# The stencil in float32r parts, the attention residual transposed straight from x1T, and a new order of the pipelined work

### What is the reference?

```python
def stage0(x, t):            # conditioned MLP block
    out = silu(scale * layer_norm2d(x) + shift) @ W_in + b_in
    out = silu(scale * layer_norm2d(out) + shift) @ W_out + b_out
    return out + x
def stage1(src):             # attention, 16 heads of 16, with a bias of 16 x 256 x 256 per batch
    x = ln(src) * (1 + scale) + shift            # this is x1
    ctx = softmax(where(mask, -inf, q @ k.T / 4 + bias)) @ v
    x = x + (ctx @ Wo + bo)                      # the residual
    return x + gelu2((ln(x) * g2 + beta2) @ W1 + b1) @ W2 + b2
def stage2(x):               # one of eight experts per batch
    r = gelu(x @ Wi[e] + bi[e]) @ Wo[e] + bo[e] + x
    return ln(r) * gamma[e] + beta[e]
def stage3(f):               # finite differences along both axes
    df = -(grad(A0*f, 0) + grad(A1*f, 1)) \
         + 0.5 * (grad2(B0*f, 0) + grad2(B1*f, 1) + grad(grad(B2*f, 1), 0) + grad(grad(B2*f, 0), 1))
    return maximum(f + df * dt, 0)
```

### What does the change do?

The stencil's matrices become float32r. Each of its two moving operands is split into a float32r copy (made by ScalarE) and the remainder (a subtraction on VectorE), and both parts are multiplied: sixteen float32r matmuls in place of eight float32 ones. ScalarE converts firstT and secondT once at the start. The residual leaves `projection` and becomes a function of its own, four transposes (is_transpose) of x1T into the projection's bank, issued before the next batch's x1T is written; x1T_kept and its copy go. The order of the work in all five bodies is written anew, the loop now beginning behind the stencil, and some banks are exchanged.

```diff
-        firstT, secondT = sb("firstT", [CH, SEQ]), sb("secondT", [CH, SEQ])
+        firstT, secondT = sb("firstT", [CH, SEQ], f32r), sb("secondT", [CH, SEQ], f32r)
+        first_parts, second_parts = sb("first_parts", [2, CH, DIM], f32r), sb("second_parts", [2, CH, DIM], f32r)
-        x1T, x1T_kept_sb = sb("x1T", [CH, SEQ]), sb("x1T_kept", [CH, SEQ])
+        x1T = sb("x1T", [CH, SEQ])
...
+        def residual(pe, dst):
+
+            for r in range(CH):
+                for c in range(CH):
+                    last = pe.matmul(dst[:, r, c * P:(c + 1) * P], x1T[:, c, r * P:(r + 1) * P], ident[:, :], is_transpose=True,
+                                     start=r == 0 and c == 0, stop=False, skip_group_check=True)
+            return last
+
         def projection(pe, dst):
 
             for r in range(CH):
                 for g in range(HALVES):
-                    last = pe.matmul(dst[:, r, :], attnT[:, g, r * P:(r + 1) * P], w_o[:, g, :], start=g == 0, stop=g == HALVES - 1)
-                    if g == 0:
-                        for c in range(CH):
-                            pe.matmul(dst[:, r, c * P:(c + 1) * P], x1T_kept_sb[:, c, r * P:(r + 1) * P], ident[:, :], start=False, stop=False)
+                    last = pe.matmul(dst[:, r, :], attnT[:, g, r * P:(r + 1) * P], w_o[:, g, :], start=False, stop=g == HALVES - 1, skip_group_check=True)
             return last
 
         def stencil(pe, dst):
 
+            terms = [(m, t, k) for k in range(CH) for m, t in ((firstT, first_parts), (secondT, second_parts))]
             for r in range(CH):
-                for k in range(CH):
-                    pe.matmul(dst[:, r, :], firstT[:, k, r * P:(r + 1) * P], diff[:, 0, k, :], start=k == 0, stop=False)
-                    last = pe.matmul(dst[:, r, :], secondT[:, k, r * P:(r + 1) * P], prod[:, 2, k, :], start=False, stop=k == CH - 1)
+                for n, (m, t, k) in enumerate(terms):
+                    for a in range(2):
+                        last = pe.matmul(dst[:, r, :], m[:, k, r * P:(r + 1) * P], t[:, a, k, :], start=n == 0 and a == 0, stop=n == 3 and a == 1)
             return last
...
# tensor_body, behind the next batch's statistics
+            if tail is not None:
+                residual(pe, G[2])
...
# tensor_body: what now stands between the second inverse_rows and the projection, and behind it
+                inverse_rows(pe, 1).then_inc(inv_rows_done, 1)
+                settle(pe, inv_ready, 2)
             if attention is not None:
                 pe.wait_ge(k_ready, 1)
                 pe.wait_ge(q_ready, 1)
                 scores(pe, 0).then_inc(scores_done, 1)
-                settle(pe, k_ready, 1)
-            if tail is not None:
-                pe.wait_ge(probsT_ready, 4)
-                values(pe, 3)
-                settle(pe, probsT_ready, 4)
-                pe.wait_ge(inv_ready, 1)
-                inverse_rows(pe, 1).then_inc(inv_rows_done, 1)
-                settle(pe, inv_ready, 1)
-            if front is not None:
-                pe.wait_ge(act1_ready, 1)
-            if attention is not None:
-                pe.wait_ge(q_ready, 2)
-            if front is not None:
-                feature_major(pe, G[0], w_in, gate).then_inc(mm1_done, 1)
...
             if tail is not None:
                 pe.wait_ge(attnT_ready, 2)
                 projection(pe, G[2]).then_inc(proj_done, 1)
...
+                pe.wait_ge(k_ready, 2)
+            if front is not None:
+                pe.wait_ge(act1_ready, 1)
+                feature_major(pe, G[0], w_in, gate).then_inc(mm1_done, 1)
...
# tensor_body, at its end, and at the start of the next pass
+            if last is not None:
+                pe.wait_ge(second_parts_ready, 1)
+                stencil(pe, G[2]).then_inc(stencil_done, 1)
+                settle(pe, second_parts_ready, 1)
...
             if last is not None:
                 pe.wait_ge(x3_ready, 1)
                 transposes(pe, G[1], x3).then_inc(x3T_done, 1)
...
# scalar_body
-                act.activation(x1T_kept_sb[:, :, :], x1T[:, :, :], ACT.Copy)
+                act.activation(first_parts[:, 0, :, :], diff[:, 0, :, :], ACT.Copy).then_inc(first_high_ready, 1)
+                act.activation(second_parts[:, 0, :, :], prod[:, 2, :, :], ACT.Copy).then_inc(second_high_ready, 1)
...
# vector_body
+                dve.tensor_tensor(out=first_parts[:, 1, :, :], in0=diff[:, 0, :, :], in1=first_parts[:, 0, :, :], op=ALU.subtract)
+                dve.tensor_tensor(out=second_parts[:, 1, :, :], in0=prod[:, 2, :, :], in1=second_parts[:, 0, :, :], op=ALU.subtract).then_inc(second_parts_ready, 1)
```

More of the change, by code:

```diff
@@ L129, in build_program @@
         grids = [hidden[:, 4:6, :], hidden[:, 6:8, :], res[:, :, :], x2[:, :, :], xn2[:, :, :]]
+        s_first, s_second = hidden[:, 0:2, :], hidden[:, 2:4, :]
         ang = field[:, :, :].rearrange("p c (a n) -> p (c a) n", n=BATCHES)
@@ L160, in build_program @@
[L160 to L163, removed]
@@ L395, in sync_body @@
         def sync_body(sp, front, attention, tail, last):
+            if tail is not None:
+                sp.wait_ge(bias_free1, 1)
+                sp.dma_start(bias[:, 1, :, :, :], side("fside", tail, 3)).then_inc(bias_loaded3, 16)
+                settle(sp, bias_free1, 1)
             if attention is not None:
@@ L419, in sync_body @@
                 settle(sp, x_free, 1)
-            if last is not None:
-                sp.wait_ge(ex2_free, 1)
-            if tail is not None:
[L423 to L426, removed]
+            if front is not None:
+                sp.dma_start(mask_u8[:, :, :], chunked("mask", front)).then_inc(mask_loaded, 16)
             if tail is not None:
@@ L448, in sync_body @@
             if attention is not None:
-                sp.wait_ge(bias_free1, 1)
-                sp.dma_start(bias[:, 1, :, :, :], side("fside", attention, 3)).then_inc(bias_loaded3, 16)
-                settle(sp, bias_free1, 1)
+                sp.wait_ge(bias_free0, 1)
+                sp.dma_start(bias[:, 0, :, :, :], side("fside", attention, 2)).then_inc(bias_loaded2, 16)
+                settle(sp, bias_free0, 1)
+            if tail is not None:
+                one = expert_of(sp, tail)
+                sp.dma_start(w_ex1[:, :, :], d["L2_cond_Wi"][one, :, :].rearrange("a (c p) n -> p (a c) n", p=P)).then_inc(ex1_loaded, 16)
+                one = expert_of(sp, tail)
+                sp.dma_start(w_ex2[:, :, :], d["L2_cond_Wo"][one, :, :].rearrange("a (c p) n -> p (a c) n", p=P)).then_inc(ex2_loaded, 16)
             if last is not None:
@@ L460, in tensor_body @@
             if last is not None:
[L461 to L493, removed]
+                pe.wait_ge(x3_ready, 1)
+                transposes(pe, G[1], x3).then_inc(x3T_done, 1)
+                settle(pe, x3_ready, 1)
             if tail is not None:
@@ L499, in tensor_body @@
             if last is not None:
-                pe.wait_ge(x3_ready, 1)
-                transposes(pe, G[1], x3).then_inc(x3T_done, 1)
-                settle(pe, x3_ready, 1)
+                pe.wait_ge(ex1_loaded, 16)
+                pe.wait_ge(x3T_ready, 1)
+                hidden_part(pe, G[0], w_ex1, x3T, 0).then_inc(ex1_done, 1)
+                settle(pe, x3T_ready, 1)
+                settle(pe, ex1_loaded, 16)
             if tail is not None:
@@ L576, in tensor_body @@
                 values(pe, 2)
-                pe.wait_ge(probsT_ready, 4)
+            if attention is not None:
+                pe.wait_ge(x1T_ready, 1)
+                feature_major(pe, G[0], w_k, x1T).then_inc(k_done, 1)
+                settle(pe, x1T_ready, 1)
+            if last is not None:
+                pe.wait_ge(ex2_read, 1)
+            if attention is not None:
+                feature_major(pe, G[1], w_q, x1T).then_inc(q_done, 1)
+            if last is not None:
+                settle(pe, ex2_read, 1)
+            if tail is not None:
+                pe.wait_ge(probsT_ready, 4)
+                values(pe, 3)
+                settle(pe, probsT_ready, 4)
+                pe.wait_ge(inv_ready, 2)
+                inverse_rows(pe, 1).then_inc(inv_rows_done, 1)
+                settle(pe, inv_ready, 2)
             if attention is not None:
@@ L605, in tensor_body @@
                 transposes(pe, ST[0], probs[:, 0, :, :]).then_inc(probsT_done, 1)
+                pe.wait_ge(k_ready, 2)
+            if front is not None:
+                pe.wait_ge(act1_ready, 1)
+                feature_major(pe, G[0], w_in, gate).then_inc(mm1_done, 1)
+                settle(pe, act1_ready, 1)
+            if attention is not None:
+                settle(pe, k_ready, 2)
+            if tail is not None:
+                pe.wait_ge(proj_read, 1)
+            if attention is not None:
+                row_major(pe, G[2], x1T, w_v).then_inc(v_done, 1)
+            if tail is not None:
+                settle(pe, proj_read, 1)
+            if attention is not None:
```

(256 more changed lines are left out.)

575 lines of the change are left out of this document (172 added, 403 removed).

### What did one profiled run look like?

How to read it: one execution, slowest core, us unless ns; L and a number is a source line. 1 busy time by engine, 2 the same in 40 slices (tenths; PEclk the granted TensorE clock), 3 DMA queues, 4 the chain that set the end, 5 groups by cost and what they waited for, 6 DMA issues and landing times.

```text
span 2134.2 us, 43070 instructions
## 1 busy us (share of the span) xinstructions
PE 2016.0 (94%) x13272; PEld 1639.2 (77%) x13272; DVE 1387.4 (65%) x4453; ACT 1364.3 (64%) x3651; POOL 1418.0 (66%) x1194
## 2 busy tenths in 40 slices
PE   4699999999999999999999999999999999999986
PEld 4478777887777787877788777778787778787764
DVE  3767666667767666767666766766776766676541
ACT  1576666667666667666666666666766666666651
POOL 0557766677766677776667776667777666777643
PEclk9899999999999999999999999999999999999998
DMA  5243333333343333333233333332333323333310
GB/s 195 102 147 122 132 122 99 127 107 120 132 141 108 108 101 133 125 132 122 95 123 116 120 132 137 104 117 97 127 135 132 122 95 113 125 120 132 127 57 11
DMA packets 113031, 251.28 MB, mean 118 GB/s; under 512 B 19426, under 2 KB 83170, under 8 KB 96610
## 3 DMA queue, kind: packets, MB, share of 16 engines
q1 hardware_dynamic: 109506, 246.64, 33.7%
q10 hardware_dynamic: 3488, 4.19, 0.6%
HBM read 242.42 MB, written 8.39 MB: 118 GB/s over the span
## 4 chain that ended last, share of the span: by engine, by line
PE 80%; DVE 7%; issue 6%; DVEq 3%; ACT 2%; POOLq 1%; POOL 0%; DMA 0%; ACTq 0%; SPq 0%
PE G L226 21%; PE G L220 18%; PE ST L198 10%; PE G L205 5%; PE G L212 5%; PE ST L234 5%; PE C L242 3%; PE G L256 3%; PE G L266 3%; PE G L267 3%; PE G L198 2%; DVE edge L374 1%; DVE inv_wide L366 1%; DVEq L375 1%; PE G L259 1%
## 5 line engine op out<-in xcount | busy, mean ns | idle before, releaser
L386 POOL TENSOR_TENSOR bias<-mask_far,bias 128x512 f32<-128x512 f32 x512 | 689.1, 1365 | 15.4 <-POOLq L174 15.4
L281 ACT ACTIVATE probs<-probs,neg_max 128x256 f32<-128x256 f32 x1024 | 508.9, 499 | 218.2 <-DVE neg_max L344 207.2
L344 DVE CUSTOM_DVE_ANT_0 probs<-ST,bias 128x256 f32<-128x256 f32 x1024 | 382.7, 416 | 231.2 <-PE ST L234 229.8
L198 PE MATMUL ST<-ident,probs 128*128 128x128 f32 x2048 | 275.8, 275 | 3.1 <-ACT probs L281 2.7
L198 PEld LDWEIGHTS ST<-ident,probs 128*128 128x128 f32 x2048 | 236.2, 141 | 50.3 <-issue 25.3
L389 POOL TENSOR_TENSOR prod<-coef,y 128x512 f32<-128x512 f32 x192 | 252.3, 1314 | 32.7 <-issue 23.0
L220 PE MATMUL G<-hT,w_ex 128*128 128x256 f32 x1024 | 237.2, 385 | 18.3 <-ACT hidden L287 17.5
L381 POOL TENSOR_TENSOR rstdB<-varB,consts 128x2 f32<-128x2 f32 x96 | 67.7, 705 | 256.9 <-POOLq L174 256.7
L220 PE MATMUL G<-hT,w_ff 128*128 128x256 f32 x1024 | 236.9, 380 | 1.1 <-ACT hT L274 1.1
L226 PE MATMUL G<-w_ex,hidden 128*128 128x256 f32 x1024 | 235.9, 385 | 0.0
L220 PEld LDWEIGHTS G<-hT,w_ex 128*128 128x128 f32 x1024 | 189.3, 190 | 58.0 <-ACT hidden L287 30.3
(11 more groups left out here) (162 smaller groups left out, 3601.2 us busy)
## 6 DMA issues: line engine op xcount, KB each, us to landing
bias<-in_fside SPq DMA_DIRECT2D x128, 1024.0 KB, 4.8
w_ex<-in_L_cond_Wo SPq DMA_DIRECT2D x32, 1024.0 KB, 5.7
w_ex<-in_L_cond_Wi SPq DMA_DIRECT2D x32, 1024.0 KB, 7.5
ex_rows<-in_ex_rows SPq DMA_DIRECT2D x32, 384.0 KB, 6.7
xT<-in_xT SPq DMA_DIRECT2D x32, 256.0 KB, 2.8
x<-in_x SPq DMA_DIRECT2D x32, 256.0 KB, 2.7
out<-res SPq DMA_DIRECT2D x32, 256.0 KB, 2.2
w_ff<-in_L_cond_W ACTq DMA_DIRECT2D x2, 1024.0 KB, 11.8
```

Source lines behind the costliest of these rows:

```text
L198: last = pe.transpose(dst[:, c, r * P:(r + 1) * P], src[:, r, c * P:(c + 1) * P], ident[:, :])
L281: return act.activation(p, p, ACT.Exp, scale=-1.0, bias=neg_max[:, h % 2, r, h:h + 1], accum_out=denom[:, r, column(h):column(h) + 1])
L344: return dve.tensor_tensor_reduce(out=probs[:, h % RING, r, :], in0=ST[h % HEADS_PER_GROUP][:, r, :], in1=bias[:, h // HEADS_PER_GROUP % B ...
L386: return pool.tensor_tensor(out=t, in0=mask_far[:, :, :], in1=t, op=ALU.subtract)
```

### What were the times without the change?

| | |
|---|---|
| median of 3 runs | 2137.23 us (2135.46 to 2137.25) |
| profiled execution, own time | 2136.06 us |
| its span | 2134.2 us |
| mean granted TensorE clock | 0.988 |
| PE busy | 2016.0 us, 94% |
| PEld (weight loads) busy | 1639.2 us, 77% |
| DVE busy | 1387.4 us, 65% |
| ACT busy | 1364.3 us, 64% |
| POOL busy | 1418.0 us, 66% |

### Did it help?

The edit saved 1.6% of the run time.

The changed kernel takes 2103.25 us (median of four executions; 2102.28 to 2103.70) against 2137.14 us for the kernel before, also of four: ratio 0.9843, 95% interval 0.9826 to 0.9860, so 34 us or 1.6% faster.

A forecast was written before the change was run, and what follows sets the result against it. The prediction took TensorE to bound the loop: some 1.9 us a batch saved on stencil and residual, 62 us over 32 batches, less 7 us of extra waiting, gives 2137 - 62 + 7 = 2082 us, between 2045 and 2115.

The forecast's parts named there:

- the 48 us (32 x 1.5): Stencil: sixteen float32r matmuls replace sixteen float32 instructions, taken nearer half their cost; saves 1.0 to 1.8, say 1.5 us a batch.
- the range: Whole kernel: forecast of 2082 us, between 2045 and 2115 us.
- The 55 us: Whole kernel: 62 us saved on TensorE less 7 us of extra waiting, from 2137 to 2082 us.
- 14 from the residual: Residual: four transposes at 0.44 us replace identity matmuls at 0.88 us, saving 0.44 us a batch.
- the chance of 0.06: Whole kernel: the chance given to the time staying the same.
- that of 0.80: Whole kernel: the chance given to the changed kernel being faster.
- TensorE bounds the loop: Loop: PE stops only about 1.6 us in a 62.9 us pass, so what leaves PE leaves the time.
- the two savings on it: TensorE: residual 0.44 us and stencil 1.5 us, some 1.9 us a batch, 62 us over 32 batches.
- Extra waiting of 0.2 us a pass, 7 us in all: New order: less cover between second inverse_rows and projection, x3 transposes right behind the stencil; adds 0.2 us a pass, 7 us.
- Both engines are a third idle, so this costs only where it delays an operand of PE: ScalarE swaps one copy for two, VectorE gets two subtractions; costs only where a PE operand is delayed.
- The strongest way to the other side: Float32r no faster, only the residual's 14 us saved, new waits take 32 us: about 2155 us; slower had chance 0.14.

### Why was the prediction right in direction and range, and where its sum was off?

**The main cause.** The 34 us come from the new order and the new residual, and not from the float32r stencil. With the new order alone (float32 stencil, residual from a kept copy) the kernel took 2122.87 us, 14 less than the 2136.73 us of the kernel before beside it. With the residual transposed straight from x1T as well it took 2100.59 us, another 22 less. The float32r parts on top give the changed kernel, 2103.25 us, which by the intervals (0.9815 to 0.9848 and 0.9826 to 0.9860) is no difference, and by the pass is 0.13 us worse (61.92 and 62.05 us). Added before the new residual, the parts brought 6 us (2122.87 to 2116.74 us), and the residual then 13.5; in neither order of undoing do they bring the 48 us (32 x 1.5) that the prediction gave them. No run has the old order with the new residual or the parts, so what these would be worth there is open.

**That the time fell into the range is in part luck.** The 55 us that it forecast were 48 from the stencil and 14 from the residual, less 7 for waiting. Taken one after the other, the order brought 14, the residual 22, and the stencil took back 3. A large term that came to nothing was made up for, in part, by two others that came out better than forecast. At 1.6% the gain is also small: whoever calls less than 2% the same time must look to the chance of 0.06, not to that of 0.80.

**TensorE bounds the loop, and the two savings on it: right.** The prediction took 0.44 us a pass for the residual and 1.5 us for the stencil. The traces show four transposes in 0.44 us in place of 0.88 us of matmuls, and a stencil of 2.01 us in place of 3.56. So the sum of 1.9 us a pass, 62 us in all, did leave TensorE's work. That TensorE's work sets the pass was right too: with the matmuls of the kept copy put back alone, 0.44 us of its work, the pass grew by 0.39 us (62.05 to 62.44).

**Extra waiting of 0.2 us a pass, 7 us in all: the term that was mis-sized.** The pass shrank by 1.13 us and not by 1.99, so about 0.86 us went into waiting, and that is the net of opposite things that the prediction did not separate. The new order by itself took 0.55 us off the pass (63.18 to 62.63 us) where the prediction had it add waits, at the projection, w_in and the x3 transposes; the steady waits for gate and for the experts' hidden units had gone, and the x3 transposes never wait. The new residual took 0.27 us more off than its 0.44 (without the parts). Making the parts put much more back: in the stretch from the stencil's end to the scores behind the first expert output product, the changed kernel takes 13.35 us, and with a float32 stencil 11.68. These 1.67 us eat the 1.54 us that float32r saves in the stencil. With the two subtractions taken away the stretch takes 11.96 us, so 1.39 of the 1.67 us are theirs. In the other 0.28 TensorE waits for the experts' hidden units; whether the two copies on ScalarE cause that, or only that TensorE comes there 1.54 us sooner, was not measured apart.

**"Both engines are a third idle, so this costs only where it delays an operand of PE": right as a rule, wrong in what was made of it.** The prediction did not ask what stands behind the new instructions. In the trace VectorE runs its instructions in the order in which `vector_body` has them, and the two subtractions (1010.73 to 1013.98 us) stand ahead of the addition that makes x3 and of the logits of head 8. These logits start at 1016.61, though their scores were under way from 1013.90. They feed the exponentials, their transposes, and on ScalarE, in its own order, the experts' gelu, for which TensorE waits (0.73 us a pass, 0.41 without the subtractions). With the subtractions taken away the kernel took 2061.52 us. With the same subtractions put at the end of VectorE's pass, where it waits for the next xT, it took 2063.93 us. So their place costs about 39 us, 1.30 us a pass (62.05 and 60.75), and their execution as such about 2.4, which is within the spread of the runs (2060.47 to 2063.90 and 2061.71 to 2065.84). The version with the late subtractions reads the second parts of the batch before, so it shows the price of the place and is not a replacement. Against the kernel with the float32 stencil (2100.59 us) it is 37 us faster: so much the float32r stencil would be worth if its preparation delayed nothing.

**The subtractions also took more than twice their time.** At the end of the pass, where GpSimd is idle, a subtraction takes 0.69 us. In the changed kernel, beside GpSimd's tensor operations, the two take 1.58 and 1.75 us by the median, and the GpSimd operations of 128x512 that overlap them 1.54 and 1.71 us (the latter overlaps the scale behind them as well) in place of the 1.27 us of those just before. The Trainium skill, SBUF — State Buffer, section "Who interferes with whom", says that a VectorE instruction with two SBUF inputs contends with a GpSimd instruction that reads SBUF, and that what they share is an exclusive lock. The trace agrees: the first subtraction starts at 1010.73 us, inside a GpSimd operation that ends at 1011.75, and ends 0.55 us after it; the second starts inside the next one, which ends at 1013.43, and again ends 0.55 us after it. How the 39 us divide between the place and this stretching was not measured apart, since the move changed both.

**The residual: 0.44 us of work, worth 0.39 or 0.71 us a pass.** The kernel with the float32 stencil gained 0.71 us a pass by it, the changed kernel 0.39 (62.44 to 62.05; 13.5 us in all). In both, steady waits went too: that of the projection for attnT fell from 13.5 to 6.1 us over the span, and that of the scores for probsT (13.3 and 13.1 us) went but for single cases. In the changed kernel some of this was lost again behind the stencil, where the exponentials are late: the stretch to the scores is 13.35 us, and 13.00 with the kept copy, while with a float32 stencil it is the same with either residual (11.68 and 11.67). That is about the 0.32 us by which the two gains differ. That four transposes placed ahead of the attention values give the exponentials cover is argued from the order, not shown; the copy that was put back stood at another place on ScalarE than in the kernel before, which may be part of the difference.

**The strongest way to the other side** had float32r run no faster than float32. It did not happen: its matmuls follow one another at 0.12 us, against 0.22 us for each of the two instructions of a float32 one. What came near it was another path: a saving on the bounding engine spent again by the work that prepares its operands.

### What carries over to other kernels?

When the engine that bounds the loop gets cheaper work at the price of preparation on another engine, price the preparation by its place in that engine's queue: look up what stands behind it and who waits for that, not the engine's idle share. Two element-wise instructions on VectorE, a third idle, cost 39 us here in one place and next to nothing in another. And when a change has several parts, undo each by itself: here the part that saved most on TensorE brought nothing where its subtractions stood, and the two others made the whole gain.

### What did the hardware show that was not expected?

- A VectorE subtraction of 128x512 with both operands in SBUF took 0.69 us with GpSimd idle and 1.58 and 1.75 us (two instructions, medians) beside GpSimd's tensor operations, which themselves went from 1.27 to as much as 1.71 us.
- Float32r matmuls of 128x128 by 256 columns follow one another at about 0.12 us (sixteen in 2.01 us, each with its weight load), float32 ones at 0.44 us (eight in 3.55 us).
